# Transposed q and k projections in fp32r pieces, and attention on 48-row stacks in two halves of the array

**Profile.** The page is one execution under the profiler, slowest core; times in us unless marked ns, Lnnn a source line. Parts: engine busy times, 40 slices in busy tenths (PEclk is TensorE's granted clock), DMA queues, the critical chain, the costliest instruction groups (busy, mean ns, idle before and its releaser), DMA issues. The chain is left out here.

```text
span 1423.9 us, 23822 instructions
## 1 busy us (share of the span) xinstructions
PE 1120.6 (79%) x7206; PEld 696.1 (49%) x7206; DVE 848.4 (60%) x1768; ACT 686.5 (48%) x1070; POOL 356.2 (25%) x542
## 2 busy tenths in 40 slices
PE   3887999999973789879999999635629999899940
PEld 2666333333321457653333333224529888888830
DVE  2454977777702577878777776035733656565636
ACT  3454065566561346642655655513314666566611
POOL 1020021111110343201111112114631344354423
PEclk9877599999996888876999999856759999999975
DMA  3000000000004200000000000033123677677644
GB/s 107 1 1 0 2 9 10 9 9 9 13 9 126 64 25 1 1 1 1 10 11 10 9 9 10 11 105 79 34 82 134 218 245 231 221 237 235 209 152 158
DMA packets 60180, 99.95 MB, mean 70 GB/s; under 512 B 18572, under 2 KB 36364, under 8 KB 56662
## 3 DMA queue, kind: packets, MB, share of 16 engines
q1 hardware_dynamic: 50774, 77.10, 17.5%
q0 software_dynamic: 9344, 22.07, 4.7%
HBM read 81.26 MB, written 22.71 MB: 73 GB/s over the span
## 5 line engine op out<-in xcount | busy, mean ns | idle before, releaser
L1001 DVE TENSOR_REDUCE b_mraw<-b_psU 128x1 f32<-128x512 f32 (+3 forms) x768 | 384.1, 551 | 115.3 <-PE b_psU L1027 69.2
L982 ACT ACTIVATE b_pt<-b_psE 128x1024 f32<-128x1024 f32 (+1 forms) x384 | 295.8, 813 | 211.8 <-PE b_psE L1044 210.3
L1024 PE MATMUL b_psU<-k,q 96*128 (+4 forms) x768 | 249.1, 361 | 14.5 <-PEq L56 3.6
L1044 PE MATMUL b_psE<-q,k 99*128 (+4 forms) x768 | 189.8, 334 | 23.0 <-ACT b_pt L982 17.5
L1064 PE MATMUL b_psO<-b_pt,b_vg 128*32 128x512 f32 (+3 forms) x1536 | 164.2, 515 | 15.0 <-ACT b_ob L972 11.0
L1024 PEld LDWEIGHTS b_psU<-k,q 96*128 (+1 forms) x768 | 76.7, 100 | 196.3 <-DVE b_mraw L1001 83.7
L1498 PE MATMUL m_psG<-m_x_hi,m_gu_hi 128*128 128x256 f32 x416 | 121.0, 291 | 0.0
L926 POOL TENSOR_SCALAR_AFFINE_SELECT b_pt<-b_pt 128x512 f32<-128x512 f32 (+1 forms) x96 | 74.4, 792 | 180.3 <-ACT b_pt L982 180.2
L1044 PEld LDWEIGHTS b_psE<-q,k 99*128 (+1 forms) x768 | 66.0, 99 | 108.3 <-ACT b_pt L982 43.1
L1498 PE MATMUL m_psG<-m_x_lo,m_gu_hi 128*128 128x256 f32 x416 | 118.9, 286 | 0.0
L1498 PE MATMUL m_psG<-m_x_hi,m_gu_lo 128*128 128x256 f32 x416 | 118.9, 286 | 0.0
(11 more groups left out here) (268 smaller groups left out, 2002.0 us busy)
## 6 DMA issues: line engine op xcount, KB each, us to landing
m_raw_gu<-in_gu SPq DMA_DIRECT2D x27, 1024.0 KB, 4.9
m_raw_dn<-in_dn SPq DMA_DIRECT2D x27, 512.0 KB, 4.2
ctx_scratch<-b_ob SPq DMA_DIRECT2D x128, 32.0 KB
c_inv<-rden_scratch SPq DMA_DIRECT2D x64, 64.0 KB
c_ctx_raw<-ctx_scratch SPq DMA_DIRECT2D x16, 256.0 KB, 3.8
x<-in_x SPq DMA_DIRECT2D x8, 256.0 KB, 4.6
den_scratch<-b_ob SPq DMA_DIRECT2D x128, 2.0 KB
c_w_raw<-in_wd SPq DMA_DIRECT2D x8, 256.0 KB, 3.3
```

Source lines behind the costliest of these rows:

```text
L982: nc.scalar.activation(pt[n % P_BUFS][:, j, 0:width], psE[u % 2][:, 0:width], ACT.Exp, scale=scale).then_inc(s_p, 1)
L1001: nc.vector.tensor_reduce(mraw[:, (u // len(UNITS)) * NB + qb, slot:slot + 1], psU[u % U_BUFS][:, 0:nk], AX.X, ALU.max).then_inc(s_max, 1)
L1024: last = nc.tensor.matmul(out[:, 0:nk], head(gm, j, qb * P, P), keys(gm, k0, nk), start=True, stop=not diagonal)
L1044: last = nc.tensor.matmul(psE[u % 2][:, col:col + w], keys(g, kb * P, P, STACK + MROWS), head(g, j, q0, w, STACK + MROWS), start=True, sto ...
```

**Old kernel.**

| | before |
|---|---|
| median of 3 runs | 1423.95 us (1421.37 to 1427.02) |
| profiled execution, its span | 1423.9 us |
| TensorE matmul busy | 1120.6 us, 79% |
| TensorE weight loads busy | 696.1 us, 49% |
| VectorE busy | 848.4 us, 60% |
| ScalarE busy | 686.5 us, 48% |
| GpSimd busy | 356.2 us, 25% |
| HBM read, written | 81.26 MB, 22.71 MB |

**Reference program.**

```python
N_HEADS, N_KV, HEAD_DIM, S = 32, 8, 16, 1024
x = x + _layernorm(attention(_layernorm(x)))

def attention(hidden_states):
    qkv = jnp.einsum('bsh,oh->bso', hidden_states, w_qkv) + b_qkv
    qkv = qkv.reshape(B, S, N_KV, Q_PER_KV + 2, HEAD_DIM)
    q, k, v = ...                       # 4 query heads, one key and one value head per kv group
    q = _rope(q, cos, sin)
    k = _rope(k, cos, sin)
    k = jnp.repeat(k, Q_PER_KV, axis=2)
    v = jnp.repeat(v, Q_PER_KV, axis=2)
    scores = jnp.einsum('bqhd,bkhd->bhqk', q, k) * SM_SCALE
    scores = jnp.where(mask[None, None], scores, jnp.finfo(scores.dtype).min)   # causal here
    probs = jax.nn.softmax(scores, axis=-1)
    ctx = jnp.einsum('bhqk,bkhd->bqhd', probs, v).reshape(B, S, HIDDEN)
    return jnp.einsum('bsh,oh->bso', ctx, w_dense) + b_dense
```

**Change tried.** The row phases now project q and k transposed: the weights are the stationary operand, two blocks of tokens (256 columns) the moving one, in six chunks of 128 rows; only v keeps tokens on the partitions. The rotation works on whole chunks with row tables; the result is split into two fp32r pieces, which are stored to DRAM. Attention loads, for each kv group, stacks of 48 rows (q: high, high, low; k: high, low, high), once to array rows 0 to 63 and once to rows 64 to 127, four groups deep. Units use the lower copy and scores, with the 3 rows of maxima, the upper one; the mask is added by two matmuls of 64 rows; the order of units mixes wide and narrow ones, and one unit is laid behind each score tile. Loops over groups are written out. The bias, 1 row of a matmul before, is added with the rotation (q, k) or the copy (v). The core of the diff:

```diff
-SLOTS = 6
-STACK = SLOTS * HD
+HALF = HD // 2
+STACK = 3 * HD
 MROWS = 3
 VW = 32
+QUART = 2 * P
+CHUNKS = 7
+WCOLS = CHUNKS * P
...
-          "s_rest2", "s_low", "s_turn01", "s_take01", "s_turn23", "s_take23", "s_take_k"]
+A_HOPS = ["a_rstd", "a_apply", "a_turn", "a_high", "a_low", "p_q0a", "p_q0b", "p_q1a", "p_q1b", "p_ka", "p_kb", "p_va",
+          "p_vb", "r_hi", "r_lo"]
...
+            def keep(m):
+
+                quarter, u = m // 3, m % 3
+                at = slice(quarter * QUART, (quarter + 1) * QUART)
+                sp.wait_ge(s_rlo, m + 1)
+                for part, piece in ((0, r_hi[m % 2]), (1, r_lo[m % 2])):
+                    if u < 2:
+                        sp.dma_start(io["q_parts"][part, u, :, :, at].rearrange("f p t -> p f t"),
+                                     piece[:].bitcast(F32)).then_inc(s_keep[m % 2], 16)
+                    else:
+                        sp.dma_start(io["k_parts"][part, :, at], piece[:, 0, :].bitcast(F32)).then_inc(s_keep[m % 2], 16)
...
+            def rope_high(i, u):
+                if i % 2 == 0:
+                    return
+                m = 3 * (i // 2) + u
+                width = 2 if u < 2 else 1
+                act.wait_ge(s_turned, adds(m + 1))
+                if m >= 2:
+                    act.wait_ge(s_keep[m % 2], 32 * (m // 2))
+                nc.scalar.copy(r_hi[m % 2][:, 0:width, :], turned[m % 2][:, 0:width, :]).then_inc(s_rhi, 1)
...
+            def rope_add(i, u):
+                if i % 2 == 0:
+                    return
+                m = 3 * (i // 2) + u
+                pool.wait_ge(s_rope, ropes(m + 1))
+                if m >= 2:
+                    pool.wait_ge(s_rlo, m - 1)
+                c, s_, out = t_cos[m % 2], t_sin[m % 2], turned[m % 2]
+                if u < 2:
+                    nc.gpsimd.tensor_tensor(out[:, 0, :], c[:, 0, :], s_[:, 1, :], ALU.subtract).then_inc(s_turned, 1)
+                    nc.gpsimd.tensor_tensor(out[:, 1, :], c[:, 1, :], s_[:, 0, :], ALU.add).then_inc(s_turned, 1)
+                else:
+                    nc.gpsimd.tensor_tensor(out[:, 0, :], c[:, 0, :], s_[:, 0, :], ALU.add).then_inc(s_turned, 1)
...
+            def parts_of(i, u, half):
+                if i % 2 == 0:
+                    return
+                quarter = i // 2
+                m = 3 * quarter + u
+                if half == 0:
+                    if m == 0:
+                        pe.wait_ge(s_w_lo, len(splits))
+                    if u == 0:
+                        pe.wait_ge(s_n_lo, i + 1)
+                    if m >= 2:
+                        pe.wait_ge(s_rope, ropes(m - 1))
+                at = slice((2 * u + half) * P, (2 * u + half + 1) * P)
+                hi, lo = n_hi[quarter % 2], n_lo[quarter % 2]
+                for k in range(KC):
+                    for j, (wt, a) in enumerate(((wq_hi, hi), (wq_hi, lo), (wq_lo, hi))):
+                        last = nc.tensor.matmul(psQ[m % 2][:, half, :], wt[:, k, at], a[:, k, :],
+                                                start=(k == 0 and j == 0), stop=(k == KC - 1 and j == 2))
+                if half == 1:
+                    last.then_inc(s_qk, 1)
...
+            def values_of(i, half):
+                if i % 2 == 0:
+                    return
+                quarter = i // 2
+                if half == 0 and quarter >= 1:
+                    pe.wait_ge(s_v, quarter)
+                at, cols = slice(half * P, (half + 1) * P), slice(6 * P, 7 * P)
+                hi, lo = n_hi[quarter % 2], n_lo[quarter % 2]
+                for k in range(KC):
+                    for j, (a, wt) in enumerate(((hi, wq_hi), (hi, wq_lo), (lo, wq_hi))):
+                        last = nc.tensor.matmul(psV[:, half, :], a[:, k, at], wt[:, k, cols],
+                                                start=(k == 0 and j == 0), stop=(k == KC - 1 and j == 2))
+                last.then_inc(s_vp, 1)
...
-UNITS = [(qb, k0, min(512, (qb + 1) * P - k0), k0 // 512) for qb in range(NB) for k0 in range(0, (qb + 1) * P, 512)]
-N_UNITS = REP * len(UNITS)
+MAXIMA = REP * NB
+UNITS = [(j, qb, k0, min(512, (qb + 1) * P - k0)) for j in range(REP) for qb in range(NB)
+         for k0 in range(0, (qb + 1) * P, 512)]
+UNITS.sort(key=lambda unit: -unit[3])
+N_UNITS = len(UNITS)
+UNITS = [UNITS[(u // 2) if u % 2 == 0 else N_UNITS - 1 - u // 2] for u in range(N_UNITS)]
...
+QH = P // 2
...
+Q_BUFS = 4
+LOW, HIGH = 0, 64
...
+            def load(g, base, signal):
+
+                c, h0 = g // 4, 4 * (g % 4)
+                into_q, into_k = q[g % Q_BUFS], k[g % Q_BUFS]
+
+                def q_part(part):
+                    rows = io["q_parts"][part, c].rearrange("f (d h) t -> (f d) h t", h=2 * NKV)
+                    return rows[:, h0:h0 + REP, :]
+
+                def k_part(part):
+                    return io["k_parts"][part].rearrange("(d f g) t -> g f d t", f=2, g=NKV)[g]
+
+                both = q_part(0).unsqueeze(0).to_broadcast([2, HD, REP, S])
+                sp.dma_start(into_q[base:base + 2 * HD].bitcast(F32), both).then_inc(signal, 16)
+                sp.dma_start(into_q[base + 2 * HD:base + 3 * HD].bitcast(F32), q_part(1)).then_inc(signal, 16)
+                for slot, part in enumerate((0, 1, 0)):
+                    sp.dma_start(into_k[base + slot * HD:base + (slot + 1) * HD].bitcast(F32), k_part(part)
+                                 ).then_inc(signal, 16)
+
+            def group(g):
+
+                if g >= Q_BUFS:
+                    sp.wait_ge(s_sc, N_EXP * (g - Q_BUFS + 1))
+                load(g, LOW, s_low[g % Q_BUFS])
+                load(g, HIGH, s_high[g % Q_BUFS])
...
+            for n in range(Q_BUFS):
+                nc.gpsimd.memset(k[n][96:P].bitcast(F32), 1.0).then_inc(s_ones, 1)
+            pool.wait_ge(s_ones, Q_BUFS)
...
+                j, qb, k0, nk = UNITS[u]
+                if u == 0:
+                    pe.wait_ge(s_low[g % Q_BUFS], 16 * LOADS * (g // Q_BUFS + 1))
+                if N_UNITS * g + u >= U_BUFS:
+                    pe.wait_ge(s_max, N_UNITS * g + u - U_BUFS + 1)
                 out = psU[u % U_BUFS]
                 diagonal = k0 + nk == (qb + 1) * P
-                last = nc.tensor.matmul(out[:, 0:nk], head(gm, j, qb * P, P), keys(gm, k0, nk), start=True,
-                                        stop=not diagonal)
+                last = nc.tensor.matmul(out[:, 0:nk], q[g % Q_BUFS][LOW:LOW + STACK, j, qb * P:(qb + 1) * P],
+                                        k[g % Q_BUFS][LOW:LOW + STACK, k0:k0 + nk], start=True, stop=not diagonal)
                 if diagonal:
-                    last = nc.tensor.matmul(out[:, nk - P:nk], identb[:], mask[:], start=False, stop=True)
+                    for h in range(2):
+                        last = nc.tensor.matmul(out[:, nk - P + h * QH:nk], pick[:, h, :], mask[:, h, h * QH:P],
+                                                start=False, stop=h == 1)
                 last.then_inc(s_unit, 1)
...
+            def score(g, n, j, t):
 
                 u = REP * n + j
-                if u >= 2 or is_group(g - 1):
-                    pe.wait_ge(s_p, N_EXP * g + u - 1)
-                if u == REP * (TURN + 1) and is_group(g + 1):
-                    pe.wait_ge(s_mT, g + 2)
-                for kb, q0, w, col in STEPS[n][1]:
-                    last = nc.tensor.matmul(psE[u % 2][:, col:col + w], keys(g, kb * P, P, STACK + MROWS),
-                                            head(g, j, q0, w, STACK + MROWS), start=True, stop=True)
-                last.then_inc(s_sc, 1)
+                if t == 0:
+                    if n == 0 and j == 0:
+                        pe.wait_ge(s_high[g % Q_BUFS], 16 * LOADS * (g // Q_BUFS + 1))
+                        pe.wait_ge(s_mrow, 16 * (g + 1))
+                    if u >= 2 or g >= 1:
+                        pe.wait_ge(s_p, N_EXP * g + u - 1)
+                    if u == REP * (TURN + 1) and g + 1 < NKV:
+                        pe.wait_ge(s_mT, g + 2)
+                tiles = STEPS[n][1]
+                kb, q0, w, col = tiles[t]
+                rows = slice(HIGH, HIGH + STACK + MROWS)
+                last = nc.tensor.matmul(psE[u % 2][:, col:col + w], k[g % Q_BUFS][rows, kb * P:(kb + 1) * P],
+                                        q[g % Q_BUFS][rows, j, q0:q0 + w], start=True, stop=True)
+                if t == len(tiles) - 1:
+                    last.then_inc(s_sc, 1)
...
+                    def scores(j, units):
+                        for t in range(len(STEPS[n][1])):
+                            score(g, n, j, t)
+                            for u in units[0:1]:
+                                unit(gm, u)
+                            units = units[1:]
+                        for u in units:
+                            unit(gm, u)
+
+                    def tile(t, units):
...
```

(175 more changed lines are left out.)

277 lines of the change are left out of this document (111 added, 166 removed).

**Outcome.** Change in run time: +16.8%.

The changed kernel takes 1667.54 us, the median of five runs (1658.87 to 1689.24), against 1423.95 us before: a ratio of 1.168 with a 95% interval of 1.164 to 1.172, so 17% slower.

A forecast was written before the change was run, and what follows sets the result against it. The prediction took TensorE to bound steady attention and the row phases. From 1424 us it took 72 for attention, added 16 for opening loads and took 20 for row phases: about 1348 us, range 1285 to 1415.

The forecast's parts named there:

- TensorE is the limit of steady attention, so what unloads it counts: Steady attention: TensorE busy 222 of 240 us at clock 0.98, hardly waiting; VectorE's maxima the next floor, 24.5 us a group.
- Products on separate halves of the array overlap: Attention: maxima units and scores run at once, as value products in four column groups do (160 fill only 17.3 us).
- A kv group goes from 32.5 to 28 us: Steady attention: 4.5 us less a group, over eight groups in two phases, -72 us.
- The mask's second matmul, fp32r weight loads and imperfect pairing give back 4 to 5 us a group: Attention: these costs reduce the saving of up to 9 us a group from overlap, leaving 28 us a group.
- what the overlap was to save: Attention: scores hidden under the units and the mask, shortening a kv group by up to 9 us.
- The loads cost 8 us a phase: Opening of each attention phase: waiting for stores and 1 MB of pieces, 8 us a phase, +16 us.
- The 4.9 us: Attention openings: time in which a load of 1 MB lands, cited for the charge of 8 us a phase.
- Row phases gain 20 us: Both row phases, TensorE-bound: 40 transposes a block and stack building go, 256-column products replace them; -20 us in all.
- The strongest way to the other side: Attention: no overlap, 3 us more in each of 16 groups, loads +16, no row-phase gain: about 1490 us; slower had 0.13.

**Why the prediction was wrong.**

The main cause of the slowdown is TensorE's granted clock (1 is full speed, 0.5 the lower of its two levels): it fell from 0.97 to 0.58 in the score stretches of attention, from the first to the last score product of a phase, which grew from 257 to 354 us and from 256 to 357 us, +198 us together. The second is the opening of the attention phases, from the end of the row phase to the first score, +155 us together. The row phases gave back 89 us. The clock explains the loss, but not the whole of the missing gain: with the overlap and at a clock of 0.95 a kv group of the padded kernel still took 34.4 us, against 33.0 before at 1.00.

Point by point:

- "TensorE is the limit of steady attention, so what unloads it counts": right. It stayed the limit, busy 290 of 300 us after.
- "Products on separate halves of the array overlap": right. In the trace a unit and a score product start together at 336.49 us and take 0.79 us each. With both put on the same half the score stretch took 433 us, with the overlap 354, at clocks of 0.56 and 0.58.
- "A kv group goes from 32.5 to 28 us": this is the step that failed. It went to 44 (354 over 8 groups). The sum took durations read at a clock of 0.98 and carried them over, as if the clock stayed. It didn't: products of 48 and 51 rows ran at 0.56 to 0.58, overlapped or one at a time, while TensorE was busy more than 95% of the time. The same products over 128 rows, one at a time, ran at 0.96; padded to 64 rows, overlapped, at 0.82 and 0.79. That padding alone took the kernel from 1667.5 to 1589.7 us (one run). In every added row one of the two operands is zero, so the padding adds nothing to the result: the clock went with the rows in use, not with the useful work in them.
- "The mask's second matmul, fp32r weight loads and imperfect pairing give back 4 to 5 us a group": too small, and this alone would have kept the group from 28 us. Over 128 rows, at nearly the old clock and without overlap, the new products take 320 us a phase against 257, 8 us a group, about what the overlap was to save (up to 9 us); weight loads take 188 ns against 97. The page of the kernel before already had such loads, 193 ns each in its mixture of experts. As an estimate, 96 of them a group at 91 ns more are 8.7 us; that they are the reason was not shown.
- "The loads cost 8 us a phase": 78 and 77 instead. In the first opening TensorE waited 26.5 us for the first stack and 41.1 us for 48 KB of maxima, queued behind two more groups of stacks on the same queue, while over that opening the DMA engines were busy 0.23 of the time. The 4.9 us was taken from a 1 MB load of another shape. With the first loads spread over queues of their own and the repeated piece loaded in two transfers, the wait for the maxima was 4.1 us and the kernel took 1574.3 us (one run).
- "Row phases gain 20 us": they gained 58 and 31, and at the first one the clock rose from 0.82 to 1.00 with 416 matmuls in place of 576. Right in direction, too small.
- The strongest way to the other side, 1490 us, named a lack of overlap and slower weight loads, not the clock. Its direction came true by another road.

The Trainium skill, page "TensorE: Matmul & The Clock Gate", Part 1, describes the lower clock as the default, to which TensorE falls back when it stands idle; that does not cover this case, where it fell out of a stretch that was busy 4.87 of 5 us, and the measurement decides. The skill's page "DMA: Bandwidth & Descriptors", section "Rules for kernel authors", says that an outermost dimension smaller than 16, such as a leading repeat of 2 copies, confines a transfer to at most that many DMA engines. The repeated piece has such a leading 2, and the DMA share of 0.23 over the opening fits that; with the repeat written as two transfers and the queues apart, the share was 0.97 in the first 36 us. The two edits were not run apart.

Open: how long a group would be at the full clock throughout (no run held it there with the overlap; the two groups at 0.95 are the nearest), why the clock still goes to and fro at 64 rows, and which of the two edits of the loads shortened which wait. With the padding and the loads changed together, the kernel takes 1515.1 us, 96 us more than the kernel before in the runs beside it (1419.1 us). In its profiled run, which is 83 us longer than that of the kernel before, about 65 us of them lie in the two score stretches (286 and 292 us) and 27 us ahead of them, where TensorE waits 51.9 us for the first stack in the first opening alone; the rest of the program is 8 us shorter.

**What to carry to other kernels.**

Before durations of TensorE are carried over to products of another height, ask whether the clock will stay: here products of 48 and 51 rows, even two at once and without a gap, brought it from 0.97 to 0.58, and padding them with rows that add nothing, up to the half or the whole of the array, brought it to 0.8 and 0.96 without one product more. Look at the granted clock of the stretch first when a busy engine got slower, above all at a group that did not change. Price a new data type from a group of the page that already uses it, as the 193 ns weight loads could have been. And look at what a small transfer that something waits for stands behind on its queue.

**What the runs showed of the hardware.**

| products of units and scores | at once | clock in the score stretch | its length, us |
|---|---|---|---|
| 96 and 99 rows, bf16 (before) | no | 0.97 | 257 |
| 48 and 51 rows, fp32r (the change) | yes | 0.58 | 354 |
| 48 and 51 rows, fp32r | no | 0.56 | 433 |
| 64 and 64 rows, fp32r, padded | yes | 0.82 | 287 |
| 128 and 128 rows, fp32r, padded | no | 0.96 | 320 |

In these runs the clock goes with the rows that a product uses, and a pair of 48 and 51 rows on the two halves does not hold the clock as one product of 96 rows does: that was not expected. fp32r weights of 128 columns load in 188 ns (128 rows), bf16 in 97 (99 rows), at clocks of 0.99 and 1.00.
